# Metaformer block on eight cores: the results of token group 2 by VectorE from turned sums in place of TensorE products

**Trace summary.** One profiled execution on the slowest core, in us unless ns is written; L12 is line 12 of the kernel. 1 busy time (PEld: TensorE's weight loads), 2 busy tenths in 40 slices (PEclk: granted clock), 3 DMA queues, 4 the chain that ended last, 5 costly groups with the idle time before them and its releaser, 6 DMA issues.

```text
span 269.2 us, 5927 instructions; the slowest of 8 cores (264.0 to 269.2 us)
## 1 busy us (share of the span) xinstructions
PE 233.8 (87%) x2238; PEld 162.4 (60%) x2238; DVE 199.3 (74%) x543; ACT 189.8 (71%) x298; POOL 167.0 (62%) x140
## 2 busy tenths in 40 slices
PE   0256878899989999999999999997999999999891
PEld 0244645687855777677777777776789655443230
DVE  0858798868889978888888888776258898979141
ACT  2046555548759778989999898995955676667940
POOL 0047467658039878997989879896976001102990
PEclk9999999999999999999999999999999999999999
DMA  6999989500000000060000700007002500000057
GB/s 113 186 277 282 279 214 105 106 0 2 0 0 2 2 0 5 17 102 2 2 0 2 119 0 2 2 4 118 2 2 36 81 2 0 2 1 1 2 194 273
DMA packets 13852, 17.13 MB, mean 64 GB/s; under 512 B 3488, under 2 KB 12960, under 8 KB 13824
## 3 DMA queue, kind: packets, MB, share of 16 engines
q1 hardware_dynamic: 11424, 13.54, 21.0%
q0 software_dynamic: 2112, 3.15, 7.2%
q10 hardware_dynamic: 288, 0.07, 0.1%
HBM read 10.46 MB, written 3.15 MB: 51 GB/s over the span
## 4 chain that ended last, share of the span: by engine, by line
PE 71%; DVE 7%; ACT 6%; DMA 5%; issue 5%; POOL 3%; SPq 1%; ACTq 0%; POOLq 0%; DVEq 0%
PE ps L609 9%; PE ps L716 9%; PE ps L556 7%; PE ps L642 6%; PE ps L644 6%; PE ps L646 5%; PE ps L639 5%; DMA xtok<-in_xtok 5%; PE ps L593 5%; PE ps L750 4%; PE ps L741 4%; PE ps L565 2%; PE ps L774 2%; PE ps L530 2%; PE ps L584 2%
## 5 line engine op out<-in xcount | busy, mean ns | idle before, releaser
L1610 POOL TENSOR_TENSOR pool<-pool 128x1024 f16<-128x1024 f32 x46 | 99.7, 2192 | 17.5 <-ACT pool L982 17.2
L1269 DVE TENSOR_REDUCE mxp<-ps 128x1 f32<-128x512 f32 x96 | 64.4, 689 | 11.6 <-PE ps L556 10.0
L982 ACT ACTIVATE pool<-ps 128x1024 f32<-128x1024 f32 x56 | 56.8, 1032 | 1.3 <-PE ps L609 1.3
L978 ACT ACTIVATE pool<-ps 128x1024 f16<-128x1024 f32 x46 | 47.4, 1030 | 13.0 <-PE ps L609 12.9
L642 PE MATMUL ps<-vs,pool 128*128 128x97 f16 x368 | 52.8, 206 | 0.4 <-DVEq L1198 0.4
L644 PE MATMUL ps<-vs,pool 128*128 128x96 f16 x368 | 52.7, 207 | 0.0
L646 PE MATMUL ps<-vs,pool 128*128 128x97 f16 x368 | 52.6, 205 | 0.0
L1020 ACT ACTIVATE pool<-ps,gelu_scale 128x512 f32<-128x512 f32 x48 | 31.1, 690 | 13.1 <-PE ps L741 12.9
L644 PEld LDWEIGHTS ps<-vs,pool 128*128 128x128 f16 x368 | 35.8, 97 | 6.8
L642 PEld LDWEIGHTS ps<-vs,pool 128*128 128x128 f16 x368 | 35.5, 97 | 5.8 <-issue 0.9
L556 PE MATMUL ps<-ks,qs 96*128 96x512 bf16 x96 | 36.5, 382 | 0.5 <-DVE mxp L1269 0.4
(11 more groups left out here) (179 smaller groups left out, 455.7 us busy)
## 6 DMA issues: line engine op xcount, KB each, us to landing
xtok<-in_xtok SPq DMA_DIRECT2D x7, 768.0 KB, 14.3
xtok<-shift_row POOLq DMA_DIRECT2D x4, 768.0 KB, 6.7
wide<-in_x SPq DMA_DIRECT2D x8, 192.0 KB, 12.7
out<-xtok SPq DMA_DIRECT2D x4, 384.0 KB, 2.9
xtok<-in_xtok SPq DMA_DIRECT2D x4, 192.0 KB, 7.9
out<-xtok SPq DMA_DIRECT2D x1, 768.0 KB, 3.6
out<-xtok SPq DMA_DIRECT2D x4, 192.0 KB, 2.9
wp_raw<-in_w_proj_t SPq DMA_DIRECT2D x1, 576.0 KB, 7.6
```

Of the source, the lines that this page charges most:

```text
L978: act.activation(p_hi[:, i % RING, :].rearrange("p (h n) -> p h n", h=KPU), scores, ACT.Exp, scale=SCALE).then_inc(high_act, 1)
L982: act.activation(p32[:, i % RING, :].rearrange("p (h n) -> p h n", h=KPU), scores, ACT.Exp, scale=SCALE).then_inc(exp_done, 1)
L1269: v.tensor_reduce(mxp[:, t, c:c + 1], ps[:, MAX_BANKS[n % 2], :], AX.X, ALU.max).then_inc(mx_free, 1)
L1610: g.tensor_tensor(p_lo[:, i % RING, :], p32[:, i % RING, :], p_hi[:, i % RING, :], ALU.subtract).then_inc(low_pool, 1)
```

**Starting point.**

| | before |
|---|---|
| time, median of 3 runs | 270.28 us (270.12 to 270.64) |
| the profiled execution's own time | 270.97 us |
| its span, slowest core (core 2) | 269.2 us |
| PE busy | 233.8 us (87%) |
| DVE busy | 199.3 us (74%) |
| ACT busy | 189.8 us (71%) |
| POOL busy | 167.0 us (62%) |
| POOL subtraction 128x1024 at L1610, 46 times | mean 2192 ns |
| granted TensorE clock, core 2 | 0.998 |

**Task.**

```python
t = _to_tokens(x)                       # tokens x 384
# _L0_ffn_ref(_ln_t(t), c_fc_1 (1536,32), c_fc_2 (1,12), c_proj_1 (32,1536), c_proj_2 (12,1))
w_fc = jnp.kron(c_fc_1, c_fc_2)         # 1536 x 384
w_proj = jnp.kron(c_proj_1, c_proj_2)   # 384 x 1536
h = x @ w_fc.T
h = jax.nn.gelu(h, approximate=False)
out = h @ w_proj.T
t = t + out
```

**Change tried.** Group 2 goes the way of groups 0 and 1, but on VectorE. Its four products are gone; a third turning of sums stands after `up` 8 of group 3. VectorE copies the turned sums into a part of `uf`, spreads them over `cent` with four multiplications, and adds `cent` to `xtok` in four additions, all ahead of its adds for group 3. TensorE's products are now those of group 3 alone, all at the end. The order of the stores and of GpSimd's work is as before.

```diff
-DOWN_AFTER, Z_COPY_AFTER, Z_TURN_AT, LAST_TURN_AT = 6, 15, (19, 31), (6, 8, 10)
-RESULT_AT = (43, 44, 49)
+DOWN_AFTER, Z_COPY_AFTER, Z_TURN_AT, LAST_TURN_AT = 6, 15, (19, 31, 44), (6, 8, 10)
+RESULT_AT = ()
...
-RESULTS_POOL = 2
+RESULTS_POOL, RESULTS_PRODUCTS = 2, 3
...
-    return TILE_BANKS[((NG - 1 + q - RESULTS_POOL) * TPC + t) % len(TILE_BANKS)]
+    return TILE_BANKS[((NG - 1 + q - RESULTS_PRODUCTS) * TPC + t) % len(TILE_BANKS)]
...
-                q, t = RESULTS_POOL + n // TPC, n % TPC
+                q, t = RESULTS_PRODUCTS + n // TPC, n % TPC
...
-                    pe.wait_ge(out_dve, n + 1 - len(TILE_BANKS))
+                    pe.wait_ge(out_dve, TPC + n + 1 - len(TILE_BANKS))
...
-                for n in range(len(RESULT_AT), (NG - RESULTS_POOL) * TPC):
+                for n in range(len(RESULT_AT), (NG - RESULTS_PRODUCTS) * TPC):
...
-                v.tensor_copy(ztok[:, q % 2, :, :].rearrange("p t a -> p (t a)"),
+                v.tensor_copy((ztok[:, q, :, :] if q < RESULTS_POOL else uf[:, 0, :, :]).rearrange("p t a -> p (t a)"),
                               ps[:, TURN_BANK, Z_AT:Z_AT + TPC * DR]).then_inc(zt_copied, 1)
 
+            def spread_results(q):
+
+                v.wait_ge(zt_copied, q + 1)
+                v.wait_ge(folded, NG * TPC)
+                for t in range(TPC):
+                    v.tensor_tensor(cent[:, t, :].rearrange("p (a b) -> p a b", b=DB), p2_row[:, :].rearrange("p (a b) -> p a b", b=DB),
+                                    uf[:, 0, t, :].unsqueeze(2).to_broadcast([P, DR, DB]), ALU.mult).then_inc(spread_dve, 1)
+                for t in range(TPC):
+                    v.wait_ge(spread_dve, t + 1)
+                    v.tensor_tensor(xtok[:, q, t, :], cent[:, t, :], xtok[:, q, t, :], ALU.add).then_inc(out_dve, 1)
...
                 for t in range(TPC):
-                    v.wait_ge(result_ready, (q - RESULTS_POOL) * TPC + t + 1)
+                    v.wait_ge(result_ready, (q - RESULTS_PRODUCTS) * TPC + t + 1)
...
-                for q in range(RESULTS_POOL, NG):
-                    results(q)
+                copy_zt(NG - 2)
+                spread_results(NG - 2)
+                results(NG - 1)
```

More of the change, by code:

```diff
@@ L435, in build @@
         spread_pool = sem("spread_pool")
+        spread_dve = sem("spread_dve")
         out_dve = sem("out_dve")
```

**Estimate beforehand.** The prediction took GpSimd's last group 1 add and SyncE's stores queued behind it as the bound; removed products gain nothing, VectorE's operations cost GpSimd 3.1 us: 270.3 + 3.1 = 273.4 us, range 270.9 to 274.6.

**After the run.** Run time went up by 1.1%.

| | before | after |
|---|---|---|
| time, median | 270.20 us (269.92 to 270.64, 4 runs) | 273.09 us (272.21 to 273.64, 4 runs) |
| ratio of after to before | | 1.0107, 95% interval 1.0085 to 1.0130 |
| profiled execution: its own time, its span | 270.97, 269.2 us | 273.64, 271.8 us |
| DVE busy | 199.3 us | 206.1 us |
| POOL busy | 167.0 us | 169.6 us |

A forecast was written before the change was run, and what follows sets the result against it.

The forecast's parts named there:

- GpSimd's last add and the stores queued behind it on SyncE set the end: End of kernel: GpSimd's last group 1 add, 263.08 us, gates SyncE's fixed-order stores; some 3.6 us of issuing follow.
- the products removed and the earlier GELU buy nothing: Group 2's four products on TensorE: GELU and group 3 may run some 0.4 us earlier, without moving GpSimd.
- the eight operations cost GpSimd 3.1 us: GpSimd's group 1: VectorE's four spreads and four adds delay it up to 3.7 us, taken as 3.1 with edge overlap.
- The ratio: GpSimd's loss during overlap with a two-SBUF-operand VectorE operation: about 1.2 us of 1.44, from a 3.42 us subtraction.
- The rival: GpSimd's group 1: short VectorE operations slip between its accesses, it ends at 263.1, time stays 270.2 us; within 0.2%: 0.13.
- VectorE is through near 260 us, before group 3's first product: VectorE's group 2: eight operations from about 256 us take at most 4.4 us, ending just before group 3's first product.

**Why the prediction was right in direction and size, and where it missed.**

**The main cause.** The change puts eight VectorE operations with both sources in SBUF beside GpSimd's eight operations for group 1 (four spreads, four adds), and the two engines take turns. GpSimd ends its last add 2.58 us later (265.66 us in place of 263.08 in the trace), and six stores stand behind that add in SyncE's queue, so the end of the kernel moves with it. With the same eight operations, but the spreads taking the turned sums from PSUM and writing to PSUM, and the adds reading them there, the time was 270.36 us, a ratio to before of 1.0001 (0.9986 to 1.0016), where the change as made gave 273.09 us and 1.0107 (1.0085 to 1.0130). GpSimd's work for group 1 took 7.08 us before, 9.65 us after, and 7.06 us with the spreads in PSUM, on every core of each kernel within 0.03 us. The changed kernel's timeline, one operation a line, shows the turns (start us, us; `wide` holds the spread sums `cent`):

```profile
258.32 1.15 POOL L1605 TENSOR_TENSOR pool<-p_row,ztok 128x384 f32<-128x384 f32 x1
258.70 1.19 DVE L1446 TENSOR_TENSOR wide<-p_row,uf 128x384 f32<-128x384 f32 x1
259.44 1.16 POOL L1605 TENSOR_TENSOR pool<-p_row,ztok 128x384 f32<-128x384 f32 x1
259.81 1.19 DVE L1450 TENSOR_TENSOR xtok<-wide,xtok 128x384 f32<-128x384 f32 x1
...
264.35 1.31 POOL L1609 TENSOR_TENSOR xtok<-pool,xtok 128x384 f32<-128x384 f32 x1
264.73 0.55 DVE L1456 TENSOR_TENSOR xtok<-ps,xtok 128x384 f32<-128x384 f32 x1
```

One GpSimd spread and one VectorE operation come every 1.12 us. Before the change a spread came every 0.80 us on GpSimd, and with GpSimd's group 1 left out a VectorE operation of this kind came every 0.47 us. Together that is 1.27 us, so only 0.15 us of a pair overlaps, and each VectorE operation costs GpSimd 0.32 us. As soon as VectorE reads one source from PSUM, at 264.73 us, it is back at 0.55 us. The Trainium skill, "SBUF — State Buffer", section "SBUF: two separate sides", says that a VectorE operation with two SBUF inputs and a GpSimd operation that reads SBUF contend for one pair of ports, which the first to start holds as an exclusive lock for its whole instruction while the other blocks. The trace agrees in that it is a taking of turns. An estimate by that lock, without any overlap, is one pair every 1.27 us from the two times above, and 1.12 us was measured.

**That GpSimd's last add and the stores queued behind it on SyncE set the end** was right. SyncE's last issue ended 3.59 us after GpSimd's last add before the change and 3.60 us after it, 2.58 us apart, and the spans differ by 2.6 us. In the kernel before, moving only the store of group 1's second half to ScalarE's queue, so that the stores behind it no longer waited for GpSimd, gave a ratio of 0.9972 (0.9952 to 0.9992), and the last issue ended 0.99 us earlier, counted from the start of GpSimd's group 1. That gain of 0.8 us was smaller than the 1.5 us and more that a free queue was expected to bring: the last issue started 1.82 us earlier, but took 1.31 instead of 0.48 us.

**That the products removed and the earlier GELU buy nothing** was right. ScalarE's copy of the sums of group 3 started at 259.28 us instead of 259.75, so 0.47 us earlier, where about 0.4 was said. Leaving VectorE's spreads and adds for group 2 out of the changed kernel, so that only what TensorE is spared was left, gave 270.05 us, a ratio to before of 0.9992 (0.9979 to 1.0006), and the last issue ended 10.67 us after the start of GpSimd's group 1, the same as before.

**That the eight operations cost GpSimd 3.1 us** had the mechanism right and the term too large: it measured 2.58 us, 0.32 us for each of the eight. The ratio came from one long GpSimd operation, 3.42 us beside a VectorE operation of 1.81 us, and was carried over to short ones by the time of overlap. Short operations of this kind came every 0.47 us on VectorE and not every 0.55, and 0.15 us of each pair overlapped: 8 x (0.47 - 0.15) is 2.56 us. That the forecast of 273.4 us lay only 0.3 us above the 273.09 us measured is in part luck, as the medians differ by 2.89 us where the traces of core 2 differ by 2.6. The rival, that short operations slip between GpSimd's accesses at no cost, is refuted by the 2.58 us.

**That VectorE is through near 260 us, before group 3's first product,** was wrong. The prediction let only GpSimd pay. VectorE needed 8.8 us for the eight operations and was through with group 2 at 264.8 us; with GpSimd's group 1 left out they took 3.84 us. So TensorE's fourth product of group 3 waited 3.3 us for a PSUM bank that VectorE had yet to read. This did not decide the time, for the store of the last tile was issued 1.14 us after its add. The prediction had not weighed that slack, so that the miss cost it nothing was luck. With a PSUM bank of its own for that product the wait went, and the stretch from the start of GpSimd's group 1 to the last issue stayed at 13.25 us. The time was 272.55 us, a ratio of 1.0087 (1.0071 to 1.0103); the times alone leave room for a cost of the wait, as the two intervals overlap, and it is the unchanged stretch that rules it out.

**What to carry to other kernels.**

When work moves to VectorE, count how many of its sources lie in SBUF and what GpSimd does meanwhile: here the same eight operations cost 2.6 us with two SBUF sources and nothing measurable with one source in PSUM (ratio to before 1.0001). Then look where the outputs are stored: with stores issued in one fixed order, an engine that is off the chain of waits can gate all of them, and the chain view, which is followed back from the last computing instruction, didn't show it here. The distance from GpSimd's last operation to the last issue, 3.59 us before and 3.60 us after, did.

**What the runs showed of the hardware.**

The slow-down is mutual. For adds it depends on the sources, as the result lay in SBUF both times: VectorE adds with one source in PSUM and one in SBUF took 0.55 us beside GpSimd, whose adds came every 0.95 us; with both sources in SBUF they took up to 1.34 us, and GpSimd's came every 1.27 us. For the spreads both a source and the result were moved to PSUM, so which of the two counts was not tried apart.

TensorE's granted clock fell at the end of its wait of 3.3 us: it was 1.00 up to 265.1 us, and 0.50 once the fourth product ran. By stretches of the changed kernel (us, PE, PEld, DVE, ACT, POOL busy, granted clock, DMA share, GB/s):

```profile
259.90:262.20 2.30, 2.20 (x6) 1.06 (x6) 2.30 (x3) 0.00 (x0) 2.30 (x3) 1.00 0.00 0
262.20:265.40 3.20, 0.00 (x0) 0.01 (x1) 3.20 (x5) 0.00 (x0) 3.20 (x3) 0.96 0.68 245
265.40:267.10 1.70, 1.62 (x2) 0.49 (x2) 0.82 (x3) 0.00 (x0) 0.26 (x1) 0.50 0.31 108
```

At 1.00 (2.4 GHz) three products of two passes took 2.20 us; after the wait, at 0.50 (1.2 GHz), the fourth alone took 1.62 us. With a bank of its own for the fourth product, and so without the wait, the four took 2.85 us. Here TensorE paid for the wait and then for the clock, both within time to spare.

The time that SyncE needs to issue a store isn't fixed: 0.37 to 0.39 us when it had issued nothing for 0.4 us or more, even with the store before still under way. In six stores in a row the fourth took 0.97 or 0.98 us in every kernel, while the two of the same size behind it took 0.47 to 0.52 us where SyncE alone issued stores. With eight in a row, in the kernel without GpSimd's group 1, the fourth to the sixth took 1.03, 1.01 and 0.98 us. The last of six took 1.31 us when ScalarE's queue had issued a store 1.3 us before; that this store is the reason was not shown.
